# Key jobs in pairs over four banks, value products on four quadrants, and a shorter ending, in a perceiver block with 64 experts

## The chip, the cores and the metric

The kernel runs on one core of a Trainium2 chip, in one launch. Its time is the device time in microseconds. TensorE (PE) does matrix products into PSUM banks, its weight loads are listed as PEld; VectorE (DVE), ScalarE (ACT) and GpSimd (POOL) work on the results, SyncE (SP) issues most DMAs. Each engine runs its own instruction list in order and waits on semaphores.

## The reference

All data are fp32. There are 16 sequences of 64 tokens of width 512, so 1024 tokens.

```python
x = x + xattn(layernorm(x), ctx)      # 16 heads of 32; keys and values from ctx (128 wide); causal
x = x + attn(layernorm(x))            # 20 heads: q_a (192) -> rms -> q_b; kv_a (128 + 64 rope) -> rms
                                      # -> kv_b; head 192 + 64 rope wide, values 64 wide; causal
x = x + moe(layernorm(x))             # softmax over 64 experts, top 6 of 64, capacity 128,
                                      # expert: silu(gate) * up, width 192; plus a shared expert of width 384
```

Only the first 64 rows of each context are read, since both attentions see 64 keys.

## The kernel before

The 1024 tokens are eight tiles of 128 (two sequences each). The work of the first two attentions is one list of steps, `STEPS`, written out by hand: `first_steps()`, then `period(t)` for each tile t, then `last_steps()`. In period t the second attention of tile t runs beside the first attention of tile t+1 and the projections of tile t+2. Every engine walks the same list and takes its part of each step, so the list sets the order on each of them.

A step is a job (PE fills a PSUM bank, ACT or DVE copies it out), a score unit ("S": PE makes scores, DVE adds the mask, takes the row maximum and subtracts it, ACT takes the exponential), a rest ("R": DVE sums and inverts, POOL multiplies), or a norm. Jobs take the `JB` = 5 job banks in turn: job n waits for the copy of job n-5. The names: `xT`, `k`, `q`, `v`, `o` are the first attention's; `x2T`, `a`, `aT`, `v2_*`, `o2` the second's; `M0` to `M4` fold the query and key weights of 20 heads into one product, once; `K0` to `K4` make the keys of two head pairs each from the latent, with 6 matmuls per bank over 128 rows and 6 over 64 rows for the rope part (lines 1026 and 1031 of PE; each fp32 product shows as two MATMULs); `T*` transposes probabilities, `A*` multiplies them with values (line 1050), two banks each, x copied by ACT and y by DVE; `x3T`, `g*`, `u*`, `d*`, `gl*`, `gt*`, `rk*` belong to the experts' input, the shared expert and the routing.

A product smaller than 128x128 uses a tile of the array: the profile gives rows*columns. In the value products head parity `par` picks the rows of the array and the output rows:

```python
at, cols = par * DV, m * P + b * SQ
```

so that only the tiles (0, 0) and (64, 64) of 64x64 are used, for both sequences b.

The experts then run two at a time: tokens gathered from DRAM, turned, gate and up products (line 1121), down products (lines 1134 and 1137), scaling by DVE (line 835), and an indirect DMA by POOL that adds the rows into `sums[0]` (even experts) or `sums[1]` (odd). The last expert, 63, is not added by DMA: PE multiplies one-hot matrices `last_tokens` with its output (line 1162), and the ending adds both sums and that product and stores the result by tiles.

Of the kernel before, what the change touches and what calls it, by code (L numbers as in the profile page):

```python
# [8 lines left out]
TOK = B * SQ  # L9
# [79 lines left out]
def first_steps():  # L89

    o = norm(0, "ln1") + job(0, "k", "v", "xT", "q") + norm(1, "ln1")
    o += score(0, "a0") + both(0, "M0") + rest(0, "a0") + score(0, "a1") + both(0, "M1") + rest(0, "a1")
    o += job(0, "Ta0") + both(0, "Aa0") + job(1, "xT", "k") + job(0, "Ta1") + both(0, "Aa1") + job(1, "v") + both(0, "M2")
    o += job(0, "o") + norm(0, "ln2") + job(1, "q") + both(0, "M3") + job(0, "x2T", "a") + both(0, "M4") + job(0, "aT")
    return o


def period(t):
# [29 lines left out]
    o += job(t, "v2_2") + score(t, "b2") + both(t, "Ab0") + job(t, "Tb1") + rest(t, "b2")  # L128
    if nxt:
        o += job(t + 1, "a")  # L130
    else:
        o += job(t, "gl0")
    o += both(t, "Ab1")
    if pre:
        o += job(t + 2, "xT", "k") + job(t, "Tb2") + job(t + 2, "q") + both(t, "Ab2") + job(t + 1, "aT")
    elif nxt:
        o += job(t, "g00", "Tb2", "g01") + job(t + 1, "aT") + both(t, "Ab2") + job(t, "g02")
    else:
        o += job(t, "u00", "Tb2", "gt0") + [("exps", 0, t)] + job(t, "u01") + both(t, "Ab2") + job(t, "u02") + [("top", 0, t)]
# [34 lines left out]
def build(nc, x, ctxT, consts, wqT, wkvT, woutT, waT, lnw, mw, qrT, wvbT, woT,  # L174
# [5 lines left out]
    with hold:  # L180
# [80 lines left out]
        last_tokens = arena[:, mark:mark + NT * P].rearrange("p (a b) -> p a b", b=P)  # L261
# [36 lines left out]
        def at(s, i, k):  # L298
# [4 lines left out]
            "consts", "ctx", "x0", "x1", "x2", "wkv", "wq", "mw0", "mw1", "mw2", "mw3", "mw4", "wout", "wa", "qr",  # L303
# [13 lines left out]
        def bank_of(name, t):  # L317
            return job_bank[NTH["job"][name, t] % JB]

# [43 lines left out]
        odd_loaded = [sem(f"odd_loaded{h}") for h in range(2)]  # L363
# [10 lines left out]
        def _(sp):  # L374
            xt = x.rearrange("(t p) d -> p t d", p=P)
            for name, dst, src in (
                    ("consts", cst[:], consts), ("x0", x_all[:, 0], xt[:, 0]), ("ctx", ctxT_all, ctxT), ("wkv", WkvT, wkvT),
                    ("wq", WqT, wqT.rearrange("(k p) n -> p k n", p=P)), ("x1", x_all[:, 1], xt[:, 1]),
                    ("mw0", mw_all[:, 0], mw[0]), ("mw1", mw_all[:, 1], mw[1]),
# [58 lines left out]
            sp.wait_ge(added[1][0], 16 * (E // 2 - 1))  # L438
            for h in range(2):
                half = slice(h * NT // 2, (h + 1) * NT // 2)  # L440
                sp.dma_start(odd_sums[:, half], sums[1][h * TOK // 2:(h + 1) * TOK // 2].rearrange("(t p) d -> p t d", p=P)
                             ).then_inc(odd_loaded[h][0], 16)
                sp.wait_ge(added[0][0], 16 * E // 2)
                for t in range(h * NT // 2, (h + 1) * NT // 2):
                    sp.dma_start(x_all[:, t], sums[0][t * P:(t + 1) * P]).then_inc(even_loaded[t][0], 16)
# [7 lines left out]
        def _(pool):  # L453
# [60 lines left out]
            for e in range(E - 1):  # L514
                if e + G + LEAD < E:
                    gather(e + G + LEAD)
                add(e)
# [3 lines left out]
        def _(act):  # L521
# [6 lines left out]
            def step(kind, name, t):  # L528
# [14 lines left out]
                elif kind == "job":  # L543
                    if name[0] == "A" and name[3] == "x":
                        m, bank = pairs_of(name[1:3]), bank_of(name, t)
                        if name[1] == "a":
                            of = slice(m.start // 2, m.stop // 2)
                            to(cT[0:P // 2, of], bank[0:P // 2, 0:2 * P].rearrange("p (a b) -> p a b", b=P))
                        else:
                            to(c2T[0:DV, m.start:m.stop], bank[0:DV, 0:len(m) * P].rearrange("p (a b) -> p a b", b=P))  # L550
# [74 lines left out]
        def _(dve):  # L625
            for n in ("consts", "x0"):
                dve.wait_ge(loaded[n][0], 16)
# [11 lines left out]
            def step(kind, name, t):  # L639
# [27 lines left out]
                elif kind == "S":  # L667
# [6 lines left out]
                    else:  # L674
                        scores = s_all[:, banks.start:banks.stop, 0:len(m) * SQ].rearrange("p r (m k) -> p r m k", k=SQ)
                        dst, shape = row.rearrange("p (m r k) -> p r m k", r=2, k=SQ), [P, 2, len(m), SQ]
                    wait_unit(dve, scores_ready, name, t)
# [12 lines left out]
                elif kind == "job":  # L690
# [4 lines left out]
                    elif name[0] == "A" and name[3] == "y":  # L695
                        m = pairs_of(name[1:3])
                        if name[1] == "a":
                            of = slice(m.start // 2, m.stop // 2)
                            to(cT[P // 2:, of], bank[P // 2:, 0:2 * P].rearrange("p (a b) -> p a b", b=P))
                        else:  # L700
                            to(c2T[DV:, m.start:m.stop], bank[DV:, 0:len(m) * P].rearrange("p (a b) -> p a b", b=P))
# [151 lines left out]
            first, token = small[:, 32:40], idx_w[:, 0, E - 1:E]  # L853
            for t in range(NT):
                last = nc.vector.tensor_scalar(first[:, t:t + 1], token, float(-1 - t * P), None, ALU.add)
            last.then_inc(last_known[0], 1)
            dve.wait_ge(last_known[0], 1)
            for t in range(NT):
                last = nc.vector.tensor_scalar(last_tokens[:, t], cst[:, C_IOTA:C_IOTA + P], first[:, t:t + 1], None, ALU.is_equal)
# [367 lines left out]
```

## Time and profile before

| | before |
|---|---|
| median of 3 runs | 840.64 us (838.96 to 841.6) |
| profiled execution, time | 841.3 us |
| profiled execution, span | 837.9 us |
| busy: PE, DVE, ACT, POOL | 794.2, 389.7, 250.7, 256.3 us |
| mean granted TensorE clock | 0.993 of full |
| attention and routing | until 511 us |
| experts | 511 to 813.4 us |
| ending | 813.4 to 837.9 us |

The span runs from the first to the last instruction. Busy time is a share of work, not of what bounds: the rows further down say what each engine waited for in which stretch.

### The profile page before, as it was taken

What the parts mean: (1) busy time and instruction counts of PE and PEld (TensorE: products, weight loads), DVE (VectorE), ACT (ScalarE), POOL (GpSimd) and SP (SyncE); (2) the same over time, 40 slices, a digit from 0 to 9 for tenths busy, and PEclk for the clock granted to TensorE, in tenths of its full rate; (3) what the DMA queues carried; (4) which work ended last, traced back from release to release, by engine and by line L of the source; (5) the groups of instructions that cost most, each with busy time, mean ns of one, the idle gap of its engine ahead of it and who ended that gap; (6) DMA issues with size and microseconds to landing.
All of it is one profiled execution on the core that took longest, in us unless ns stands there. A gap on an engine that the chain in (4) does not pass through costs nothing.

```text
span 837.9 us, 15760 instructions
## 1 busy us (share of the span) xinstructions
PE 794.2 (95%) x6176; PEld 560.3 (67%) x6176; DVE 389.7 (47%) x875; ACT 250.7 (30%) x470; POOL 256.3 (31%) x221
## 2 busy tenths in 40 slices
PE   4899999999999999999999999999999999999981
PEld 3667677776767767675754566887777776777750
DVE  1557374664737567463446852343322332323324
ACT  2335244362525426244220301222222222212200
POOL 2200212111121211210002413556555655555530
PEclk9999999999999999999999999999999999999997
DMA  8741000000000000030000707999999999999858
GB/s 338 282 158 70 1 14 2 14 2 13 2 2 14 1 13 3 17 117 1 13 1 13 275 1 275 362 333 330 328 328 333 331 325 317 332 333 330 276 109 283
DMA packets 46918, 131.86 MB, mean 157 GB/s; under 512 B 8690, under 2 KB 10226, under 8 KB 46864
## 3 DMA queue, kind: packets, MB, share of 16 engines
q1 hardware_dynamic: 32672, 106.16, 34.1%
q0 software_dynamic: 14192, 24.94, 13.0%
q8 instruction: 39, 0.64, 0.3%
q14 instruction: 15, 0.12, 0.0%
HBM read 114.53 MB, written 24.90 MB: 166 GB/s over the span
## 4 chain that ended last, share of the span: by engine, by line
PE 73%; DMA 20%; DVE 2%; issue 2%; SPq 1%; ACT 0%; POOL 0%; DVEq 0%; POOLq 0%; ACTq 0%
DMA sums<-arena 10%; PE s_all L1121 9%; PE job_bank L948 8%; DMA arena<-experts_w 8%; PE job_bank L1026 7%; PE job_bank L983 5%; PE job_bank L1031 4%; PE job_bank L1050 4%; PE job_bank L922 3%; PE job_bank L917 3%; PE job_bank L1134 3%; PE job_bank L927 2%; PE job_bank L991 2%; PE job_bank L940 2%; PE job_bank L954 2%
## 5 line engine op out<-in xcount | busy, mean ns | idle before, releaser
L1121 PE MATMUL s_all<-arena 128*128 128x128 f32 x1536 | 183.0, 276 | 4.3 <-DMA arena<-experts_w 3.2
L1121 PEld LDWEIGHTS s_all<-arena 128*128 128x128 f32 x1536 | 176.5, 192 | 7.2 <-issue 3.8
L501 POOL DMA_INDIRECT sums<-arena x63 | 99.9, 1586 | 121.5 <-DVE arena L835 79.5
L463 POOL TENSOR_TENSOR arena<-arena,rden 128x512 f32<-128x512 f32 (+1 forms) x40 | 38.3, 956 | 320.5 <-DVE rden L689 320.5
L532 ACT COPY arena<-job_bank 128x512 f32<-128x512 f32 (+4 forms) x146 | 72.0, 501 | 84.4 <-PE job_bank L917 26.4
L643 DVE COPY arena<-job_bank 128x384 f32<-128x384 f32 (+4 forms) x120 | 67.4, 571 | 41.5 <-PE job_bank L1050 26.9
L492 POOL DMA_INDIRECT arena<-x3n_rows,arena x64 | 67.1, 1049 | 41.2 <-issue 35.7
L614 ACT ACTIVATE arena<-s_all 64x384 f32<-64x384 f32 x64 | 30.9, 483 | 143.7 <-PE s_all L1121 143.7
L604 ACT COPY arena<-job_bank 128x512 f32<-128x512 f32 x64 | 37.4, 585 | 121.4 <-PE job_bank L1107 121.4
L835 DVE TENSOR_SCALAR arena<-job_bank,arena 128x512 f32<-128x512 f32 x64 | 45.1, 746 | 55.2 <-PE job_bank L1137 33.3
L948 PE MATMUL job_bank<-arena 128*128 128x512 f32 x160 | 70.0, 592 | 0.0
L1026 PEld LDWEIGHTS job_bank<-arena 128*128 128x128 f32 x480 | 57.3, 192 | 12.9 <-issue 12.7
L1026 PE MATMUL job_bank<-arena 128*128 128x128 f32 x480 | 62.7, 281 | 0.0
L1134 PE MATMUL job_bank<-arena 128*128 128x512 f32 x128 | 60.3, 594 | 1.4 <-issue 1.4
L948 PEld LDWEIGHTS job_bank<-arena 128*128 128x128 f32 x160 | 30.0, 190 | 35.4 <-issue 35.4
L822 DVE TENSOR_TENSOR arena<-arena,s_all 64x256 f32<-64x256 f32 x32 | 13.5, 423 | 84.9 <-ACT arena L614 84.8
L542 ACT ACTIVATE arena<-arena 128x512 f32<-128x512 f32 (+1 forms) x40 | 23.5, 588 | 74.2 <-DVE arena L684 74.2
L1107 PEld LDWEIGHTS job_bank<-cst,arena 128*128 128x128 f32 x256 | 28.4, 141 | 25.2 <-issue 24.9
L983 PE MATMUL job_bank<-x3nT,arena 128*128 128x512 f32 x96 | 43.6, 600 | 0.0
L744 DVE TENSOR_TENSOR x_all<-x_all,job_bank 128x512 f32<-128x512 f32 x16 | 11.0, 687 | 68.3 <-PE job_bank L948 59.1
L471 POOL TENSOR_TENSOR arena<-arena,cst 128x512 f32<-128x512 f32 x32 | 32.3, 1042 | 33.4 <-ACT arena L532 33.4
L825 DVE TENSOR_TENSOR arena<-arena,s_all 64x128 f32<-64x128 f32 x32 | 9.3, 290 | 69.8 <-ACT arena L614 69.8
(127 smaller groups left out, 1081.7 us busy)
## 6 DMA issues: line engine op xcount, KB each, us to landing
arena<-experts_w SPq DMA_DIRECT2D x64, 640.0 KB, 11.2
arena<-experts_w SPq DMA_DIRECT2D x64, 512.0 KB, 8.0
arena<-mw SPq DMA_DIRECT2D x5, 960.0 KB, 15.4
arena<-woT SPq DMA_DIRECT2D x1, 2560.0 KB, 11.4
sums<-arena SPq DMA_DIRECT2D x8, 256.0 KB, 10.4
x3n_rows<-arena SPq DMA_DIRECT2D x8, 256.0 KB, 2.0
sums<-x_all SPq DMA_DIRECT2D x2, 1024.0 KB, 9.2
arena<-sums SPq DMA_DIRECT2D x2, 1024.0 KB, 6.7
```

The costliest lines, as they stand in the source:

```text
L463: nc.gpsimd.tensor_tensor(p, p, rden[:, n % 3, 0:heads].unsqueeze(2).to_broadcast([P, heads, SQ]), ALU.mult).then_inc(norm_done[0], 1)
L492: nc.gpsimd.indirect_dma_start(gx[:, e % G], None, x3n_rows, bass.IndirectOffsetOnAxis(row_of[:, e:e + 1], 0), bounds_check=TOK - 1, oob_i ...
L501: nc.gpsimd.indirect_dma_start(sums[e % 2], bass.IndirectOffsetOnAxis(row_of[:, e:e + 1], 0), eo[:, e % G], None, bounds_check=TOK - 1, oo ...
L532: copies(nc.scalar.copy(dst, bank_of(name, t)[:, :] if src is None else src), name, t)
L604: nc.scalar.copy(gxT[:, r % 2], turn_bank[r % 2][:, :]).then_inc(gxT_copied[0], 1)
L643: copies(nc.vector.tensor_copy(dst, bank_of(name, t)[:, :] if src is None else src), name, t)
L835: nc.vector.tensor_scalar(eo[:, r % G], eo_bank[r % 2][:, :], w, None, ALU.mult).then_inc(eo_ready[0], 1)
L948: last = mm(bank[:, :], c2T[:, k], WoT[:, k], start=k == 0, stop=k == MH // 2 - 1)
L983: last = mm(bank[:, :], w[:, k, m * P:(m + 1) * P], x3nT[:, k, h * 512:(h + 1) * 512], start=k == 0, stop=k == KD - 1)
L1026: mm(bank[par][:, of], MT[:, m + par, of], klT, start=c == 0, stop=False)
L1121: last = mm(gu_bank[r % 2][:, m * P:(m + 1) * P], w[:, k, m], gxT[:, r % 2, k * P:(k + 1) * P], start=k == 0, stop=k == KD - 1)
L1134: mm(eo_bank[par][:, :], hid_e[:, (2 * q + par) % 4, 0:P], w_pair[q][:, of:of + D], start=True, stop=False)
```

## The change

- The first loads are x0, the first tile of ctx, wkv, then consts; the rest of ctx comes after mw0. DVE and PE wait for consts only where they use it.
- M2 is moved ahead of Ta0, and x2T of tile 0 ahead of M3.
- K0 and K1, and K2 and K3, are made together in four banks: all products over 128 rows, then those over 64. In the period Ta0 comes ahead of R a1, and K3 ahead of Ta1; at the end of a period xT, k, Tb1 and a stand between Ab0 and Ab1, and q, Tb2, aT ahead of Ab2.
- In the value products the second sequence's output goes to the other half of the output rows, so that all four quadrants are used; each copy is done in two pieces.
- Experts 62 and 63 both skip the adding DMA and go through PE; sums are loaded by tiles, sums[0] after expert 60's add, sums[1] after 61's; both sums are added first and the product last.

```diff
-    o += score(0, "a0") + both(0, "M0") + rest(0, "a0") + score(0, "a1") + both(0, "M1") + rest(0, "a1")
-    o += job(0, "Ta0") + both(0, "Aa0") + job(1, "xT", "k") + job(0, "Ta1") + both(0, "Aa1") + job(1, "v") + both(0, "M2")
-    o += job(0, "o") + norm(0, "ln2") + job(1, "q") + both(0, "M3") + job(0, "x2T", "a") + both(0, "M4") + job(0, "aT")
+    o += score(0, "a0") + both(0, "M0") + rest(0, "a0") + score(0, "a1") + both(0, "M1") + rest(0, "a1") + both(0, "M2")
+    o += job(0, "Ta0") + both(0, "Aa0") + job(1, "xT", "k") + job(0, "Ta1") + both(0, "Aa1") + job(1, "v")
+    o += job(0, "o") + norm(0, "ln2") + job(1, "q") + job(0, "x2T") + both(0, "M3") + job(0, "a") + both(0, "M4") + job(0, "aT")
...
-    o += both(t, "K0")
     if nxt:
-        o += rest(t + 1, "a0") + score(t + 1, "a1")
-    o += both(t, "K1")
+        o += rest(t + 1, "a0")
+    o += both(t, "K0", "K1")
+    if nxt:
+        o += score(t + 1, "a1")
     if t:
         o += job(t - 1, "x3T")
     if nxt:
-        o += rest(t + 1, "a1") + job(t + 1, "Ta0")
-    o += job(t, "v2_0") + score(t, "b0") + both(t, "K2")
+        o += job(t + 1, "Ta0") + rest(t + 1, "a1")
+    o += job(t, "v2_0") + score(t, "b0") + both(t, "K2", "K3")
     if nxt:
         o += job(t + 1, "Ta1")
-    o += rest(t, "b0") + both(t, "K3")
+    o += rest(t, "b0")
...
+    o += job(t, "v2_2") + score(t, "b2") + both(t, "Ab0")
+    if pre:
+        o += job(t + 2, "xT") + rest(t, "b2") + job(t + 2, "k") + job(t, "Tb1") + job(t + 1, "a") + both(t, "Ab1")
+        o += job(t + 2, "q") + job(t, "Tb2") + job(t + 1, "aT") + both(t, "Ab2")
+    elif nxt:
+        o += job(t, "g00") + rest(t, "b2") + job(t, "Tb1") + job(t + 1, "a") + both(t, "Ab1") + job(t, "g01", "Tb2") + job(t + 1, "aT")
+        o += both(t, "Ab2") + job(t, "g02")
     else:
-        o += job(t, "u00", "Tb2", "gt0") + [("exps", 0, t)] + job(t, "u01") + both(t, "Ab2") + job(t, "u02") + [("top", 0, t)]
+        o += job(t, "gl0") + rest(t, "b2") + job(t, "Tb1", "u00") + both(t, "Ab1") + job(t, "gt0", "Tb2") + [("exps", 0, t)]
+        o += job(t, "u01") + both(t, "Ab2") + job(t, "u02") + [("top", 0, t)]
...
-                    at, cols = par * DV, m * P + b * SQ
+                    at, cols = (par + b) % 2 * DV, m * P + b * SQ
...
+        def values(name, t, par, b):
+            m, half, q = pairs_of(name[1:3]), (par + b) % 2 * DV, slice(b * SQ, (b + 1) * SQ)
+            dst, of = (cT, slice(m.start // 2, m.stop // 2)) if name[1] == "a" else (c2T, slice(m.start, m.stop))
+            src = bank_of(name, t)[half:half + DV, 0:(of.stop - of.start) * P].rearrange("p (a t) -> p a t", t=P)
+            return dst[par * DV:(par + 1) * DV, of, q], src[:, :, q]
...
+            def keys(t, first, count):
+                n = NTH["job"][f"K{first}x", t]
+                loads("qr")
+                wait_copied(pe, ("aT", t), *(n + k - JB for k in range(2 * count)))
+                bank = [job_bank[(n + k) % JB] for k in range(2 * count)]
+                for k, dst in enumerate(bank):
+                    for c in range(3):
+                        of = slice(c * P, (c + 1) * P)
+                        mm(dst[:, of], MT[:, 2 * first + k, of], klT, start=c == 0, stop=False)
+                for j in range(count):
+                    for c in range(3):
+                        of = slice(c * P, (c + 1) * P)
+                        for par in range(2):
+                            rows = slice(par * DR, (par + 1) * DR)
+                            last = mm(bank[2 * j + par][:, of], QRT[rows, first + j, of], krT[rows], start=False, stop=c == 2)
...
-            sp.wait_ge(added[1][0], 16 * (E // 2 - 1))
-            for h in range(2):
-                half = slice(h * NT // 2, (h + 1) * NT // 2)
...
+            sp.wait_ge(added[0][0], 16 * (E // 2 - 1))
+            for t in range(NT):
+                sp.dma_start(x_all[:, t], sums[0][tokens(t)]).then_inc(even_loaded[t][0], 16)
+                if t == 1:
+                    sp.wait_ge(added[1][0], 16 * (E // 2 - 1))
+                for k in range(2) if t == 1 else range(t, t + 1) if t else ():
+                    sp.dma_start(odd_sums[:, k], sums[1][tokens(k)]).then_inc(odd_loaded[k][0], 16)
...
-                mm(last_bank[t][:, :], last_tokens[:, t], eo[:, (E - 1) % G], start=True, stop=True).then_inc(last_filled[0], 1)
+                mm(last_bank[t][:, :], last_tokens[:, 0, t], eo[:, (E - 2) % G], start=True, stop=False)
+                mm(last_bank[t][:, :], last_tokens[:, 1, t], eo[:, (E - 1) % G], start=False, stop=True).then_inc(last_filled[0], 1)
```

## Rows read from the trace of the kernel before

**Rows 1.** The page: busy time of each engine.

```profile
PE 794.2 (95%) x6176; PEld 560.3 (67%) x6176; DVE 389.7 (47%) x875; ACT 250.7 (30%) x470; POOL 256.3 (31%) x221
```

**Rows 2.** Busy time by stretch: us and busy per engine, clock, DMA share, GB/s.

```profile
199.50:248.90 49.40, 49.13 (x473) 34.36 (x472) 29.52 (x64) 21.50 (x40) 8.83 (x9) 1.00 0.02 7
...
813.40:837.90 24.50, 7.10 (x16) 2.96 (x16) 10.10 (x16) 0.00 (x0) 1.55 (x1) 0.75 0.81 266
```

**Rows 3.** Chain that ended last, 0 to 56 us: start, us, what.

```profile
9.08 2.04 PE job_bank L899 x8
...
13.03 0.83 PE job_bank L911 x4
...
46.04 0.72 issue
```

**Rows 4.** Busy time by stretch: the DMA rate in the first microseconds.

```profile
2.00:4.00 2.00, 0.00 (x0) 0.00 (x0) 0.00 (x0) 0.00 (x0) 0.00 (x0) 1.00 0.89 322
4.00:6.00 2.00, 0.00 (x0) 0.00 (x0) 0.88 (x2) 0.46 (x1) 0.00 (x0) 1.00 0.64 206
```

**Rows 5.** Instructions in order of time, 0 to 42 us.

```profile
5.54 1.28 ACT L536 ACT_TABLE_LOAD   x1 [5.54 <-DVE small L655]
```

**Rows 6.** TensorE's waits, 0 to 511 us: total, times, longest.

```profile
PE job_bank L1050 <- DVE arena L643: 3.0, 2, 2.0
...
PE job_bank L954 <- POOL arena L463: 0.5, 1, 0.5
```

**Rows 7.** Chain that ended last, one period, 199 to 252 us.

```profile
201.46 1.53 PE job_bank L1026 x12
203.00 0.87 PE job_bank L1031 x12
...
207.28 0.59 PE job_bank L911 x4
...
208.31 1.01 PE job_bank L940 x8
209.32 0.86 PE s_all L1075 x8
210.18 0.59 PE s_all L1079 x8
...
213.76 1.34 PE job_bank L1026 x12
...
215.97 0.60 PE job_bank L1050 x32
...
228.36 0.93 PE job_bank L1050 x32
...
239.16 0.61 PE job_bank L1050 x16
```

**Rows 8.** Instructions in order of time, 199 to 250 us: DVE and ACT.

```profile
201.51 0.69 DVE L680 TENSOR_TENSOR arena<-s_all,cst 128x512 f32<-128x512 f32 x1 [0.26 <-PE s_all L1066]
...
203.68 0.63 ACT L542 ACTIVATE arena<-arena 128x512 f32<-128x512 f32 x1 [0.32 <-DVE arena L684]
...
208.31 0.69 DVE L688 TENSOR_REDUCE den<-arena 128x8 f32<-128x512 f32 x1 [0.23 <-ACT arena L542]
208.54 0.59 ACT L532 COPY x3nT<-job_bank 128x512 f32<-128x512 f32 x1
...
209.15 0.64 DVE L643 COPY arena<-job_bank 128x512 f32<-128x512 f32 x1
```

**Rows 9.** Instructions in order of time near the end.

```profile
808.22 1.55 POOL L501 DMA_INDIRECT sums<-arena  x1 [0.30 <-issue]
...
813.48 1.10 PE L1162 MATMUL job_bank<-arena 128*128 128x512 f32 x2 [1.61 <-DVE arena L835]
```

**Rows 10.** Chain that ended last, 800 to 838 us: its last piece.

```profile
833.43 1.20 DVE x_all L873 x2
```

**Rows 11.** Busy time by stretch: two microseconds of the ending.

```profile
832.00:834.00 2.00, 0.00 (x0) 0.00 (x0) 2.00 (x5) 0.00 (x0) 0.00 (x0) 0.50 1.04 400
```

**Rows 12.** Instructions in order of time, 535 to 562 us.

```profile
546.51 1.87 DVE L859 TENSOR_SCALAR arena<-cst,small 128x128 f32<-128x128 f32 x8
```

More of the change, by code:

```diff
@@ L302, in build @@
         loaded = {n: sem(f"loaded_{n}") for n in (
-            "consts", "ctx", "x0", "x1", "x2", "wkv", "wq", "mw0", "mw1", "mw2", "mw3", "mw4", "wout", "wa", "qr",
+            "consts", "ctx0", "ctx", "x0", "x1", "x2", "wkv", "wq", "mw0", "mw1", "mw2", "mw3", "mw4", "wout", "wa", "qr",
             "wvb", "wo", "lnw", "gate", "sg", "su", "sd")}
@@ L376, in _ @@
             for name, dst, src in (
-                    ("consts", cst[:], consts), ("x0", x_all[:, 0], xt[:, 0]), ("ctx", ctxT_all, ctxT), ("wkv", WkvT, wkvT),
+                    ("x0", x_all[:, 0], xt[:, 0]), ("ctx0", ctxT_all[:, 0:P], ctxT[:, 0:P]), ("wkv", WkvT, wkvT), ("consts", cst[:], consts),
                     ("wq", WqT, wqT.rearrange("(k p) n -> p k n", p=P)), ("x1", x_all[:, 1], xt[:, 1]),
-                    ("mw0", mw_all[:, 0], mw[0]), ("mw1", mw_all[:, 1], mw[1]),
+                    ("mw0", mw_all[:, 0], mw[0]), ("ctx", ctxT_all[:, P:TOK], ctxT[:, P:TOK]), ("mw1", mw_all[:, 1], mw[1]),
                     ("wout", WoutT, woutT.rearrange("(k p) n -> p k n", p=P)), ("mw2", mw_all[:, 2], mw[2]),
@@ L544, in step @@
                     if name[0] == "A" and name[3] == "x":
[L545 to L550, printed above, removed]
+                        wait_filled(act, name, t)
+                        for b in range(2):
+                            dst, src = values(name, t, 0, b)
+                            last = nc.scalar.copy(dst, src)
+                        copies(last, name, t)
                     elif name[0] == "M" and name[2] == "x":
@@ L625, in _ @@
         def _(dve):
-            for n in ("consts", "x0"):
-                dve.wait_ge(loaded[n][0], 16)
+            dve.wait_ge(loaded["x0"][0], 16)
             links = [0]
@@ L676, in step @@
                         dst, shape = row.rearrange("p (m r k) -> p r m k", r=2, k=SQ), [P, 2, len(m), SQ]
+                    if n == 0:
+                        dve.wait_ge(loaded["consts"][0], 16)
                     wait_unit(dve, scores_ready, name, t)
@@ L695, in step @@
                     elif name[0] == "A" and name[3] == "y":
[L696 to L701, printed above, removed]
+                        wait_filled(dve, name, t)
+                        for b in range(2):
+                            dst, src = values(name, t, 1, b)
+                            last = nc.vector.tensor_copy(dst, src)
+                        copies(last, name, t)
                     elif name[0] == "M" and name[2] == "y":
@@ L895, in one_bank @@
                 if name == "k":
-                    loads("ctx", "wkv")
+                    loads("ctx0" if t == 0 else "ctx", "wkv")
                     ready()
@@ L907, in one_bank @@
                     ln, src = {"xT": ("ln1", xn1), "x2T": ("ln2", xn2), "x3T": ("ln3", xn3)}[name]
+                    loads("consts")
                     ready()
@@ L1018, in two_banks @@
                                 last.then_inc(filled[(n + par) % JB][0], 1)
-                elif name[0] == "K":
-                    m = 2 * int(name[1])
-                    loads("qr")
-                    ready("aT")
-                    for par in range(2):
-                        for c in range(3):
-                            of = slice(c * P, (c + 1) * P)
-                            mm(bank[par][:, of], MT[:, m + par, of], klT, start=c == 0, stop=False)
-                    for c in range(3):
-                        of = slice(c * P, (c + 1) * P)
-                        for par in range(2):
-                            rows = slice(par * DR, (par + 1) * DR)
-                            last = mm(bank[par][:, of], QRT[rows, m // 2, of], krT[rows], start=False, stop=c == 2)
-                            if c == 2:
-                                last.then_inc(filled[(n + par) % JB][0], 1)
                 elif name[0] == "A":
@@ L1080, in scores @@
                 last.then_inc(scores_ready[0], 1)
-            pe.wait_ge(loaded["consts"][0], 16)
             for kind, name, t in STEPS:
@@ L1094, in _ @@
                         last.then_inc(table_filled[0], 1)
+                elif kind == "job" and name[0] == "K":
+                    if name in ("K0x", "K2x", "K4x"):
+                        keys(t, int(name[1]), 1 if name == "K4x" else 2)
                 elif kind == "job" and name[-1] == "x":
```

50 lines of the change are left out of this document (18 added, 32 removed).

## Prediction

> **What bounds the kernel now.** I read the page's first lines, then busy time by stretch, then the chain of work that ended last. TensorE (PE) is busy 95% of the span [rows 1]. In one attention tile (199.5 to 248.9 us) it is busy 49.13 of 49.40 us, DVE 29.52, ACT 21.50: PE is the bound there and the others have room [rows 2]. The reader should see that a saving elsewhere is worth nothing in that stretch unless PE waits for it. PE does not set the pace at the two ends: at the start its first matmul waits until 9.08 us for `wkv` [rows 3], and in the last 24.5 us it is busy 7.10 [rows 2], while sums are loaded, added and stored. So I price three places: the start, PE's own time in eight attention periods, and the tail. Each price is against the profiled execution (span 837.9, time 841.3, which is 0.66 above the median of 840.64).
>
> **Start.** Before, 360+256+512+512 KB go out up to `wkv`, and PE starts when it has landed, at 9.08 [rows 3]. Now x0, one tile of ctx (64 KB) and wkv come first: 832 KB, 0.85 MB. The stretches 2 to 4 and 4 to 6 us moved 0.64 and 0.41 MB [rows 4], so this is delivered by about 5.8: the first matmul comes 3.2 us earlier. What is late next is the layer norm: ACT waits for `consts`, now fourth (1.22 MB, about 7.2 us by the same slices and the 400 GB/s of [rows 11]), then loads its table (1.28 us [rows 5]) and does 0.3+0.2+0.55 us of std, reciprocal and norm: 9.7 us. PE's k and v take 13.03-9.08 = 3.95 us [rows 3] and end at about 9.8, so `xT`, at 13.03 before, starts at about 9.9. Gain 3.1; bounds 2.0 (consts later) and 3.3. `wq`, `mw0`, `mw1` and the rest of ctx are behind fewer or the same bytes and were not waited for, so their moves cost nothing; if that cover goes, mw2, wanted some 10 us earlier than before, would be first to be late: 7.0 MB stand in the queue up to it, at 400 GB/s 18 us after 2.5, so by 21, and it is wanted at 23.
>
> **First steps.** PE waited 3.0 us in two waits for DVE's copies of Ta0 and Ta1 [rows 6]. Ta0's copy stood behind the softmax of a1 on DVE, and Aa0 on PE behind that copy. Now PE makes M2 (2.35 us) while DVE does that softmax; then come DVE's copy of M2y (0.7) and of Ta0 (0.64), of which PE waits for about 0.9 where it waited 2.0. The second wait stays. x2T moved ahead of M3 gives `a` its copy in time: the 0.72 before it [rows 3] goes. Gain 1.1+0.6 = 1.7; bounds 0.5 and 3.
>
> **Keys in four banks.** A block of 12 full-array matmuls takes 1.34 us after full-array work and 1.53 after tiled work; 12 row-tiled ones take 0.87, of which six pairs at 0.112 are 0.67 [rows 7]. So a change of tile shape costs 0.19 and 0.20. K0 and K1 were F,R, scores, F,R; now F,F,R,R, scores: two changes less, 0.39. K2, Ta1, K3 becomes K2, K3, Ta1: one change less (0.20). Per period 0.59, for seven periods, 0.78 in the last: 4.9 us. The new wait is for four free banks at once, and behind it on PE is everything. For K2/K3 the third bank is x3T's, whose copy is queued on ACT behind the exponential of the score unit a1. From the end of S a1 on PE: DVE's three passes of 0.69, then exp 0.63, then the copy 0.59 [rows 8], with gaps about 3.6 us; PE has x3T, Ta0, v2_0 and S b0, 0.59+0.45 (four at 0.112)+1.01+0.86+0.59 = 3.5 us to do [rows 7]. A wait of 0.15 in six periods.
>
> With K3 gone from behind Ta1, Aa1 follows Ta1 by one job only. DVE copies K3y (384 columns, some 0.55 by the 0.64 for 512), then Ta1 (0.64 [rows 8]): ready 1.46 us after K3 ends, PE wants it at 1.26: 0.2 lost. DVE then does R b0 (0.68+0.2), the statistics (as long, 0.9), ACT the std (0.3), and both copy four half-size pieces: `o` can start at 4.7 us, where PE would at 4.38. So 0.32 in all, in seven periods, and whatever Aa0/Aa1 gain on PE is swallowed here. Ab2 follows Tb2 by 0.44 us of aT, the copy needs 0.55: 0.1 in six periods. Sum of new waits: 0.9+2.2+0.6 = 3.7 us; bounds 0 (if my hand timing is too pessimistic) and 8 (twice it).
>
> **Value products in four quadrants.** Before, Ab0 (32 matmuls, 64x64 tiles, 64 columns) takes 0.93: on two tiles that is 16 rounds of 0.058. Ab2 with 16 takes 0.61 [rows 7], 0.47 and a change of shape. The second batch half now writes the other column half, so four tiles have work in turn. What four tiles do at once is in the same view: the score products of line 1079, eight matmuls of 256 columns on four 64x64 tiles, take 0.59, change of shape included, where two 128x64 tiles need 0.86 for eight without one [rows 7]: 0.43 net, half. If the value products follow, 32 take 0.47: 0.46 saved on Ab0 and on Ab1, 0.23 on Ab2, 1.15 per period, 9.2 us over eight. Lower bound 0, upper 9.2 (what Aa gains goes into the wait above). The copies double in number (64x256 instead of 64x512, about 0.16 us more in all per engine and job); Ab0's are covered by PE's next work (xT or gl0), Ab1's by q; if that cover went, each would cost its 0.16. DVE has 20 us to spare per period [rows 2].
>
> What the rows say of small matmuls in a row: 32 on 64x32 tiles take 0.60 us, 19 ns each [rows 7], so starts alone need not hold 32 above 0.60. The Trainium skill, "TensorE: Matmul & The Clock Gate", section "Wait — 56ns, not 53.3ns?", has starts never closer than about 25 ns, which would leave Ab0 at 0.80, an estimate: 2.6 us over eight periods in place of 9.2, and a time of 825.6. The trace disagrees with that floor.
>
> **Last period.** gl0 moves ahead of Tb1, which waited 0.5 for POOL [rows 6]: gain 0.5. The rest of the reordering there only exchanges PE work with PE work.
>
> **Tail.** Before, SP waits for expert 62's add, then loads in two halves; the last DVE add ends at 834.63 and the last store is done at 837.9, 3.3 later [rows 10]. Now experts 62 and 63 both go through PE: 16 fp32 products instead of 8, each 0.86 (the 16 matmuls of the eight before took 7.10 us [rows 2]): from 813.48 [rows 9] to 827.3. Loads of sums[0] can begin when expert 60's add has landed (about 811.8), those of sums[1] when 61's has, issued at 808.22 [rows 9], landed 813.3. They are 4.2 MB; at 400 GB/s [rows 11] 10.5 us, so at 824 to 825 they are ahead of PE. DVE's two adds per tile (1.38) fit in PE's 1.72. The last tile: 827.3+0.1+0.69 = 828.1, its store ends 3.2 later, 831.3. Gain 6.6, and one POOL add less. If DMA holds only 300 GB/s, 6.3 MB take 21 us from 812: 833, gain 5. Upper bound 7.5. DVE makes 16 comparisons instead of 8 once after expert 7: 1.87 us more [rows 12], covered by PE's gate products of the next expert (2.7 us), since its hidden result is wanted two experts on.
>
> **Sum.** 3.1+1.7+4.9+9.2+0.5+6.6-3.7 = 22.3: a time of 819.0, 818.4 against the median. I say 819.
>
> **Rivals.**
> 1. The value products do not speed up (weight loads or starts are the limit, 29 ns each now). The mechanism: two quadrants in the same rows of the array take turns, so that four give no more than two. For: no row of 64x64 tiles with 64 columns goes faster. Against: line 1079, where they did not take turns. All else stands: 22.3-9.2 = 13.1, 828. The Trainium skill, the same page, Part 3, says that a weight load overlaps a running matmul only if it is for another row group, which is this rival.
> 2. The waits for four banks and for Ta1 are twice or three times my sum, because ACT's table loads (1.28 each [rows 5]) fall into them: 4 to 7 us more, 823 to 826. For: ACT and DVE work in a fixed order. Against: 20 us of slack per period.
> 3. The waits are none, since DVE gets its work earlier too: 815.
> 4. Slower: ACT's in-order queue becomes PE's bound in each period at the K2/K3 wait. It must exceed 22.3+3.7 us over seven periods, 3.7 us each, to lose everything; that is the whole x3T chain again, e.g. if scores a1 were read a full unit late. Nothing shows it: 850 at twice that.
> 5. No net change: only the tail gains what the waits lose; needs rival 1 and 13 us of waits.
>
> **How the numbers follow.** Chances: forecast 0.53, rival 1 0.20, rival 2 0.15, rival 3 0.08, rival 4 0.02, rival 5 0.02. 813 to 829 holds forecast, 1, 2 and 3 with the bounds of start and tail, less their far ends. About 0.3% (2.5 us) is what can be told from no change: faster 0.96, same 0.02, slower 0.02.
>
> **What would show it.** Right: first matmul at 5.8; the 24 matmuls of a key block in 2.9 and 1.5 us; Ab at 0.47 for 32; PE waits of 0.1 to 0.3 before K2, Aa1, o and Ab2 in each period; period 48.2 instead of 49.3 us; final products one row of 32 ending 14 us after expert 63; last store 3.3 us after the last add. Wrong: an Ab group of 0.8 or more (rival 1); new entries over 5 us in PE's waits on ACT or DVE (rival 2); loads of sums that end after PE (tail).

## The result and the profile after

| | before | after |
|---|---|---|
| median on the same chip | 840.46 us (838.96 to 841.6, 4 runs) | 817.52 us (816.75 to 819.73, 4 runs) |
| ratio | | 0.9732, 95% interval 0.9708 to 0.9757 |
| span of the profiled execution | 837.9 us | 815.4 us |

The forecast was 819.0. The span fell by 22.5 us, and the chain of waits gives marks by which to split it. The first `xT` is where the start ends, the first `aT` where the first steps end, the first gate product of the experts ends the attention, the first product of the last experts starts the ending:

| stretch | before | after | gain | forecast |
|---|---|---|---|---|
| start, until `xT` of tile 0 | 13.03 | 10.68 | 2.35 | 3.1 |
| `xT` to `aT` of tile 0 | 39.23 | 36.46 | 2.8 | 1.7 |
| `aT` to the first expert product | 458.8 | 447.6 | 11.2 | 10.9 |
| experts | 302.4 | 302.1 | 0.3 | 0 |
| ending | 24.4 | 18.6 | 5.8 | 6.6 |

The 10.9 are 4.9 + 9.2 + 0.5 - 3.7. The 0.3 of the experts is no gain that can be told: in the traces below the same stretch takes 302.1 to 303.6. The page's busy times answer to [rows 1]:

```profile
PE 784.1 (96%) x6192; PEld 548.5 (67%) x6192; DVE 405.5 (50%) x923; ACT 261.4 (32%) x511; POOL 254.9 (31%) x220
```

PE has 10.1 us less to do, although its 16 matmuls more make it 6.9 us busier in the ending (13.97 against 7.10, below): 17.0 less elsewhere. Nearly all of it lies between the first `aT` and the experts, before and after (start, end, length, then PE busy, clock, DMA share, GB/s):

```profile
52.26:511.07 458.81, 454.23 (x3829) 1.00 0.11 36
47.14:494.75 447.61, 438.27 (x3828) 1.00 0.11 37
```

PE's work falls by 16.0 us there, and its idle time grows by 4.8, from 4.6 to 9.3. The same by stretch (start, end, length, then PE, PEld, DVE, ACT, POOL busy, clock, DMA share, GB/s), one attention tile and the ending, answers to [rows 2]:

```profile
239.20:287.50 48.30, 47.16 (x473) 32.51 (x472) 31.54 (x69) 22.74 (x45) 8.83 (x9) 1.00 0.02 7
796.80:815.40 18.60, 13.97 (x32) 6.00 (x32) 10.59 (x16) 0.00 (x0) 0.00 (x0) 0.94 0.88 317
```

In the attention tile PE now idles for 1.14 us where it idled for 0.27: part of what its work lost came back as waits. The chain of this period answers to [rows 7]:

```profile
241.12 2.88 PE job_bank L1052 x24
243.99 1.54 PE job_bank L1058 x24
...
250.04 0.09 issue
250.12 2.92 PE job_bank L1052 x24
253.04 1.59 PE job_bank L1058 x24
...
254.65 1.25 DVE arena L646 x2
255.91 0.04 issue
255.95 0.46 PE job_bank L1039 x32
...
258.88 0.19 issue
...
269.55 0.26 ACT arena L553
269.81 0.01 issue
269.82 0.38 ACT arena L553
270.20 0.14 issue
270.33 2.82 PE job_bank L931 x8
273.15 0.62 PE job_bank L1039 x32
...
277.80 0.43 DVE arena L646
278.24 0.04 issue
278.28 0.46 PE job_bank L1039 x16
```

Read it from the top. The two pairs of key jobs are 4.42 and 4.51 us for 48 matmuls each; two single jobs would be 4.8. The piece `issue` of 0.09 is the wait for four banks. The copies of K3y and Ta1 on DVE (1.25) stand between Ta1 and Aa1. `o` waits 0.19 (in three other periods 0.03 to 0.10) behind the copies of Aa1. Then the chain leaves PE: ACT's two copies of Ab0 are what `a` (line 931) waits for, and DVE's copy of Tb2 is what Ab2 waits for. Both Aa and Ab are shorter: 0.46 for Aa1, where [rows 7] had 0.60 for a group of as many, and 0.62 for Ab1 with its change of tile shape, which was 1.08 in the same chain.

TensorE's waits between 0 and 495 us (total, times, longest) answer to [rows 6]:

```profile
PE job_bank L1039 <- DVE arena L646: 4.4, 10, 0.8
PE job_bank L931 <- ACT arena L553: 1.3, 6, 0.3
```

The ending, DVE in order of time, answers to [rows 10]; the first row is the first addition, the last ones the last:

```profile
799.88 0.69 DVE L873 TENSOR_TENSOR arena<-arena,x_all 128x512 f32<-128x512 f32 x1 [3.19 <-DMA arena<-sums]
...
809.80 0.69 DVE L876 TENSOR_TENSOR x_all<-arena,job_bank 128x512 f32<-128x512 f32 x1
810.41 0.68 DVE L873 TENSOR_TENSOR arena<-arena,x_all 128x512 f32<-128x512 f32 x1
811.20 0.69 DVE L876 TENSOR_TENSOR x_all<-arena,job_bank 128x512 f32<-128x512 f32 x1
```

PE's products run from 796.83 for 13.97 us, to 810.80. DVE ends 1.09 later and the last store 3.51 after that: 18.6 in all. By the trace's landing times the last load of sums landed at 809.97. The first store, issued at 804.00, landed at 810.03, so after all the loads, and six more followed it at 0.6 to 0.7 us each.

### The profile page after: what moved, and what is told of

It is laid out like the page before. It is cut to its first block, busy times and chain, and to the rows that moved or that the text cites. A ratio compares the mean times of both kernels' runs of the same rounds, so it can differ in the third digit from the quotient of the medians.

```text
span 815.4 us, 15889 instructions
## 1 busy us (share of the span) xinstructions
PE 784.1 (96%) x6192; PEld 548.5 (67%) x6192; DVE 405.5 (50%) x923; ACT 261.4 (32%) x511; POOL 254.9 (31%) x220
## 4 chain that ended last, share of the span: by engine, by line
PE 68%; DMA 21%; DVE 4%; issue 3%; ACT 1%; POOL 1%; SPq 0%; POOLq 0%; DVEq 0%; ACTq 0%
DMA sums<-arena 16%; PE job_bank L952 9%; PE s_all L1132 8%; PE job_bank L1052 7%; PE job_bank L987 5%; PE job_bank L1058 4%; PE job_bank L921 4%; PE job_bank L926 4%; DMA arena<-experts_w 3%; PE job_bank L931 3%; PE job_bank L944 3%; PE job_bank L995 3%; PE job_bank L1145 3%; PE s_all L1083 2%; PE s_all L1074 2%
## 5 line engine op out<-in xcount | busy, mean ns | idle before, releaser
L468 POOL TENSOR_TENSOR arena<-arena,rden 128x512 f32<-128x512 f32 (+1 forms) x40 | 38.3, 957 | 327.2 <-DVE rden L694 327.2
L537 ACT COPY arena<-job_bank 128x512 f32<-128x512 f32 (+3 forms) x106 | 55.4, 530 | 62.1 <-PE job_bank L921 21.0
L839 DVE TENSOR_SCALAR arena<-job_bank,arena 128x512 f32<-128x512 f32 x64 | 45.1, 746 | 54.7 <-PE job_bank L1148 36.5
L1052 PEld LDWEIGHTS job_bank<-arena 128*128 128x128 f32 x480 | 56.0, 192 | 10.5 <-issue 10.1
L1052 PE MATMUL job_bank<-arena 128*128 128x128 f32 x480 | 59.0, 278 | 0.3
L646 DVE COPY arena<-job_bank 128x384 f32<-128x384 f32 (+1 forms) x80 | 46.8, 593 | 22.6 <-PE job_bank L1058 13.2
L1118 PE MATMUL job_bank<-cst,arena 128*128 128x128 f32 x256 | 40.3, 281 | 1.8 <-DVE x_all L745 1.1
## 6 DMA issues: line engine op xcount, KB each, us to landing
arena<-experts_w SPq DMA_DIRECT2D x64, 640.0 KB, 10.9
arena<-woT SPq DMA_DIRECT2D x1, 2560.0 KB, 11.2
sums<-arena SPq DMA_DIRECT2D x8, 256.0 KB, 10.5
```

Of the source, the lines that this page charges most:

```text
L468: nc.gpsimd.tensor_tensor(p, p, rden[:, n % 3, 0:heads].unsqueeze(2).to_broadcast([P, heads, SQ]), ALU.mult).then_inc(norm_done[0], 1)
L537: copies(nc.scalar.copy(dst, bank_of(name, t)[:, :] if src is None else src), name, t)
L646: copies(nc.vector.tensor_copy(dst, bank_of(name, t)[:, :] if src is None else src), name, t)
L839: nc.vector.tensor_scalar(eo[:, r % G], eo_bank[r % 2][:, :], w, None, ALU.mult).then_inc(eo_ready[0], 1)
L1052: mm(dst[:, of], MT[:, 2 * first + k, of], klT, start=c == 0, stop=False)
L1118: last = nc.tensor.transpose(turn_bank[r % 2][:, k * P:(k + 1) * P], gx[:, r % G, k * P:(k + 1) * P], ident)
```

## Experiments

Each kernel differs from the one before or after the change only by what is said above its diff; the diffs are excerpts. Times compare with runs of the kernel before on the same chip. Four experiments have a single run. Runs of one kernel differ by up to 5.8 us (838.81 to 844.61 in ten runs of the kernel before), so these four are read by their stages and not by their totals. Where a stage is compared, it is by the marks of the table above.

### Value products back on two quadrants

From the kernel after. The copies are in one piece again as well, and the first attention's products go back in the same way.

```diff
...
-                                    at, cols = (par + b) % 2 * DV, m * P + b * SQ
+                                    at, cols = par * DV, m * P + b * SQ
```

> The changed kernel with one thing undone: value products on two quadrants only, each bank copied in one piece. If the quadrants carry the gain (my theory), Ab0 and Ab1 go back from 0.47 to 0.93 us and Ab2 from 0.23 to 0.47, 1.15 us a period, 9.2 over eight; what Aa loses is hidden in the waits before Aa1 and o, which shrink: 826 us, 8 to 9 above the changed kernel. If the order of jobs and the pairs of keys carry the gain (rival), at most 2 us above it, 819.

Measured: 827.55 us (824.88 to 829.06), ratio to before 0.9829 (0.9799 to 0.9860). `aT` to experts took 454.9 us, 7.3 more than after, in a period 0.6 to 0.9 more. The chain of one of its periods has the three Ab groups:

```profile
273.06 0.93 PE job_bank L1041 x32
...
278.49 1.08 PE job_bank L1041 x32
...
284.07 0.68 PE job_bank L1041 x16
```

These are the durations of the kernel before (Ab2 is 0.61 in its chain); the four quadrants bring them to 0.62 (Ab1) and 0.46 (Ab2). In the rows in order of time, overlap at the ends counted, Ab0 is 0.64 after and 1.11 before. The three differences are 0.47, 0.46 and 0.22: 1.15 a period, 9.2 in all, the forecast's term to the tenth. Of it 7.3 arrive: the wait of `a` (1.3 in the list after) is absent here. Aa0 and Aa1 take 0.67 each here and 0.46 after, but Aa1 idles 0.27 for DVE's copy here and 0.49 after, so Aa0's gain goes into that wait, as the forecast had it.

### The four quadrants alone, in the old order

From the kernel before, with the copies in two pieces, again in both attentions.

```diff
...
-                                    at, cols = par * DV, m * P + b * SQ
+                                    at, cols = (par + b) % 2 * DV, m * P + b * SQ
```

> The kernel before with only the value products on four quadrants and copies in two pieces. Theory: Ab gives 1.15 us a period and Aa0 with Aa1 (1.33 us before, two groups of 0.46 after) up to 0.4 more, since in the old order nothing waits behind them: 9 to 12 us faster, 829 to 831. Rival, order and key pairs carry it: 839 to 840.5, and the second copy piece shows as a wait.

Measured: 836.74 us (834.4 to 838.72), ratio 0.9932 (0.9910 to 0.9955): half of what was expected. `aT` to experts 454.6, only 4.2 less than before. The profiled execution had a granted clock of 0.91 between 10 and 50 us, ahead of this stretch, so its span is not compared. TensorE's waits, 0 to 507 us, tell where the rest went:

```profile
PE job_bank L959 <- POOL arena L470: 4.6, 8, 1.0
...
PE job_bank L959 <- DVE arena L763: 3.0, 6, 0.5
PE job_bank L1055 <- ACT arena L539: 1.7, 7, 0.3
```

The first, 0.5 in all before [rows 6], is now in every period. Tb1 stands behind Ab0 at once and needs the product that POOL makes for R b1, and POOL waits for DVE, whose queue has a norm and copies ahead of those sums. With Ab0 0.47 us shorter, PE reaches Tb1 before its input. The second is Tb2, five jobs behind `a`, so it needs the bank that DVE's scaling of `a` (line 763) frees. The third is Aa1 behind ACT's copies. PE's busy time in this stretch fell by 12.1 us (454.2 to 442.1, Aa's share included) and its idle time grew by 7.9 (4.6 to 12.5). So the quadrants save the work on PE here too, and the old order of steps turns about two thirds of it into waits. In the changed order xT and k stand between Ab0 and Tb1, and q between Ab1 and Tb2. That is why the parts do not add up: the order and the key pairs without quadrants bring 3.9 us (458.8 to 454.9), the quadrants alone 4.2, both 11.2.

### Key jobs one at a time

From the kernel after.

```diff
-                    if name in ("K0x", "K2x", "K4x"):
-                        keys(t, int(name[1]), 1 if name == "K4x" else 2)
+                    if name[2] == "x":
+                        keys(t, int(name[1]), 1)
```

> The changed kernel in its own order, but each key job is made by itself: full, row-tiled, full, row-tiled. Theory: two more changes of tile shape per pair, 0.19 + 0.20 us, two pairs in eight periods: 6.2 us, less the 0.1 us wait for four banks in six periods: 823. Rival: the gain of pairing comes from elsewhere (order), then within 1 us of 817.5.

Measured: 823.70 us (823.11 to 826.23), ratio 0.9800 (0.9774 to 0.9827). `aT` to experts 453.45, 5.85 more than after; a period is 48.9 us instead of 48.15. The chain of one period, K0 and K1:

```profile
242.77 1.53 PE job_bank L1052 x12
244.31 0.87 PE job_bank L1058 x12
245.18 1.53 PE job_bank L1052 x12
246.71 0.87 PE job_bank L1058 x12
```

That is 4.80 against 4.42 in the pair: two changes of tile shape, 0.19 each. K2 and K3 lose the same. In the forecast the second pair saved one change only, as Ta1 had stood between K2 and K3 and gave one anyway; by that count the term is 4.9, and by this one, in the new order, 5.85. Nothing here speaks against either.

### The ending alone

From the kernel before, with the new ending (experts 62 and 63 through PE, loads by tiles, both sums added first).

```diff
-            for e in range(E - 1):
+            for e in range(E - 2):
...
-                mm(last_bank[t][:, :], last_tokens[:, t], eo[:, (E - 1) % G], start=True, stop=True).then_inc(last_filled[0], 1)
+                mm(last_bank[t][:, :], last_tokens[:, 0, t], eo[:, (E - 2) % G], start=True, stop=False)
+                mm(last_bank[t][:, :], last_tokens[:, 1, t], eo[:, (E - 1) % G], start=False, stop=True).then_inc(last_filled[0], 1)
```

> The kernel before with only the new ending (experts 62 and 63 through TensorE, loads by tiles). Theory: the tail from the first last product to the end goes from 24.4 to 18.6 us as in the changed kernel: 5.9 us faster, 834.6. Rival: the shorter tail there came with the rest of the change (DMA state, clock), then under 4 us.

Measured: 835.36 us (832.91 to 837.7), ratio 0.9936 (0.9913 to 0.9958). From its first final product at 812.86 to its end at 831.1 are 18.2 us, where before had 24.4. The busy time of that stretch:

```profile
812.86:831.10 18.24, 13.97 (x32) 5.96 (x32) 10.41 (x16) 0.00 (x0) 0.00 (x0) 1.00 0.94 335
```

The shorter ending comes without the other parts of the change, and at the full granted clock.

### The sequences as outer loop

From the kernel after: all products of sequence 0, then all of sequence 1, still on four quadrants.

```diff
-                    for m in range(len(pairs)):
-                        for b in range(2):
+                    for b in range(2):
+                        for m in range(len(pairs)):
```

> The changed kernel with the same quadrants but another order of the value products: all of the first sequence, then all of the second, so that two quadrants have work at a time. Theory: what counts is that neighbouring products sit on four quadrants; then Ab0 and Ab1 are back near 0.93 us although all four quadrants are used, and the aT-to-experts stretch grows from 447.6 to about 455 us as with two quadrants. Rival: the array itself looks far enough ahead, or the gain is in fewer repeats per quadrant: Ab stays at 0.47.

Measured: 821.75 us (one run; before on that chip 843.67); `aT` to experts 450.7, 3.1 more than after and 4.3 less than on two quadrants. In the chain of one period Ab0, which has no change of shape ahead of it, and Ab1:

```profile
269.54 0.76 PE job_bank L1039 x30
...
274.99 0.91 PE job_bank L1039 x30
```

After, Ab1 was 0.62. The stretch lies between what the two theories expected (455, or 447.6 unchanged). The same quadrants are used equally often, and only the order of neighbours differs. So the gain needs matmuls for different quadrants close behind each other. With long stretches on two of them part of the gain stays, for which the runs show no cause.

### Tb2 ahead of q

From the kernel after: DVE's copy of Tb2 then has q (3.6 us on PE) to hide behind. In period 6 Tb2 goes ahead of g01 in the same way.

```diff
-        o += job(t + 2, "q") + job(t, "Tb2") + job(t + 1, "aT") + both(t, "Ab2")
+        o += job(t, "Tb2") + job(t + 2, "q") + job(t + 1, "aT") + both(t, "Ab2")
```

> The changed kernel with Tb2 put ahead of q (g01 in period 6), so that its copy has 3.6 us to be done before Ab2. If the wait of Ab2 for DVE is real cost: 0.2 to 0.4 us less in each of seven periods, 1.5 to 2.8 us in all, period 47.9. If it only hides POOL's product for b2 (rival), a new wait of Tb2 for POOL takes its place and nothing is gained.

Measured: 815.29 us (one run); `aT` to experts 446.2, 1.4 less than after, just under the 1.5 to 2.8 expected. This stage repeats closely: it is 447.6 in all four traces with the order of the kernel after (two of the kernel itself, adds ahead, wkv first) and 446.2 in both with Tb2 ahead of q. The end of the period in its chain:

```profile
272.15 0.37 PE job_bank L958 x2
272.52 3.57 PE job_bank L921 x32
276.09 0.44 PE job_bank L935 x4
276.53 0.39 PE job_bank L1039 x16
```

There is no DVE piece between q and Ab2 any more, where the chain after has 0.43 at 277.80. From the start of q or Tb2 to the end of Ab2 are 4.77 us, where after has 4.97 (273.77 to 278.74). The forecast had allowed 0.1 for this wait, and it is worth 0.2 in a period: small, and free to have by exchanging two jobs.

### DVE's sums one tile ahead

From the kernel after: the ending adds both sums of tile t before the product of tile t-1.

```diff
-            for t in range(NT):
-                dve.wait_ge(even_loaded[t][0], 16)
...
+            for t in range(NT + 1):
+                if t < NT:
+                    dve.wait_ge(even_loaded[t][0], 16)
...
+                if t:
+                    dve.wait_ge(last_filled[0], t)
```

> The changed kernel with DVE adding the two sums one tile ahead of the tile it finishes. In the changed kernel the last product is ready at 810.8 but the last add starts at 811.20, since DVE does that tile's other add first. Theory: 0.4 us less between the first last product and the end (18.6 to 18.2). Rival: the stores bound the end (DMA busy all through), then no change.

Measured: 819.44 us (one run); the ending is 18.8 us against 18.6. No gain shows. Eight traces with the ending of the kernel after (after itself, its repetition, and six experiments) have 18.1 to 18.9, so the expected 0.4 would be hard to see in one. Its DVE, in order of time:

```profile
802.09 0.69 DVE L874 TENSOR_TENSOR arena<-arena,x_all 128x512 f32<-128x512 f32 x1 [3.40 <-DMA arena<-sums]
803.77 0.69 DVE L874 TENSOR_TENSOR arena<-arena,x_all 128x512 f32<-128x512 f32 x1 [1.00 <-DMA arena<-sums]
...
812.93 1.28 DVE L878 TENSOR_TENSOR x_all<-arena,job_bank 128x512 f32<-128x512 f32 x2
```

DVE waited 5.0 us for loads of sums in three waits, then had no pause to speak of until 814.21, although PE was done at 812.8. DVE's sixteen additions of 0.69 are 11 us, and they begin with the first landing, so a late first load is carried to the end.

### wkv first

From the kernel after: wkv, ctx0, x0 in place of x0, ctx0, wkv.

> The changed kernel with wkv issued first, then ctx0, then x0. My prediction took loads to land in the order of issue at the full rate, which gave 5.8 us for wkv where 6.6 was measured. If they are served in order (forecast's model), wkv alone (0.5 MB) lands at about 4.5 and the first matmul starts at 4.7. If transfers issued later share the engines with it (rival), issuing it 0.9 us earlier moves it by about 0.9: first matmul at 5.8. xT comes earlier by the same unless the layer norm, x0 now third, is late.

Measured: 817.88 us (one run). PE in order of time at the start:

```profile
4.70 2.08 PE L902 MATMUL job_bank<-arena 128*128 128x128 f32 x8 [4.70 <-DMA arena<-ctxT]
6.71 1.98 PE L907 MATMUL job_bank<-arena 128*64 128x256 f32 x8
10.22 0.63 PE L915 MATMUL job_bank<-cst,arena 128*128 128x128 f32 x4 [1.54 <-DVE arena L668]
```

PE starts 2 us earlier than after (6.73) and then waits 1.5 us for the layer norm, because x0 came later. `xT` starts at 10.22 and not at 10.68, which is less than the spread of the first landings between executions (below). Here the layer norm is late (done at 10.08); in the kernel after it was done at 8.71 and PE's own `k` and `v` set the start of `xT`. The first matmul came at 4.70, as the model of landing in the order of issue has it. But x0, third here, landed at 6.70, 2.0 us after ctx0, where its 0.26 MB would take 0.65 at the 400 GB/s of [rows 11]. So that model fails for the third load, which is where wkv stands in the kernel after. The other orders of the three were not tried.

### The changed kernel again, and a version with what helped

The first is the kernel after, unchanged. The second has Tb2 ahead of q, DVE's sums one tile ahead, and five tiles of `sums[0]` loaded, instead of two, before SyncE waits for expert 61's add:

```diff
-                if t == 1:
+                if t == 4:
...
-                for k in range(2) if t == 1 else range(t, t + 1) if t else ():
+                for k in range(5) if t == 4 else range(t, t + 1) if t > 4 else ():
```

> The changed kernel once more, on the chip of the combined one, to compare the two directly: ratio to the kernel before 0.973, in every theory.

> The changed kernel with three edits: Tb2 ahead of q, DVE's sums one tile ahead, and the first five tiles of sums[0] loaded before SP waits for the add of expert 61 (two in the changed kernel). The ending is bound by DMA, as the run with the adds ahead showed, so an earlier load is what it needs: about 2.3 us of SP's waiting become loads, 0.5 to 1.5 us less from the first last product to the end. With 1.4 us from Tb2: 2 to 3 us below the changed kernel of the same call, 815. Rival: the five loads compete with the add of expert 61 that all wait for, the tail stays at 18.6 or grows, and only the 1.4 us are left.

Measured side by side, five runs each: the changed kernel 819.03 us (816.96 to 820.71), ratio 0.9737 (0.9714 to 0.9760); the combined version 815.75 us (815.07 to 816.58), ratio 0.9702 (0.9682 to 0.9721). The medians differ by 3.3 us, 0.4%; the two intervals touch, but each of the five runs of the combined version is faster than each of the changed kernel. By stage, its attention takes 446.2 us and not 447.6, its ending 18.0 and not 18.6. That is 2.0 of the 3.3; on the stages that hold the rest no edit bears. SyncE and DVE in its ending:

```profile
793.25 2.23 SPq L446 DMA_DIRECT2D x_all<-sums  x5
...
809.91 1.27 DVE L878 TENSOR_TENSOR x_all<-arena,job_bank 128x512 f32<-128x512 f32 x2
```

Its last addition ends at 811.18, 1.48 after PE's last product (1.09 in the kernel after), and its last store 2.5 later instead of 3.5. Its last load of sums landed 12.3 us after PE's first final product, in the kernel after 13.1. That is in line with loads that are out of the queue's way sooner, but 18.0 is only just below the 18.1 to 18.9 of the eight traces above, so the gain in the ending is not shown. It is the fastest version of this study.

The second trace of the unchanged kernel shows how much the first steps vary. Its `xT` and `q` of tile 0, and then this `q` in the kernel after:

```profile
10.42 1.06 PE job_bank L915 x4
12.24 5.38 PE job_bank L921 x32
...
12.21 3.82 PE job_bank L921 x32
```

The matmuls of the slow `q` start 0.21 us apart until 15.4 us and 0.11 apart from there on; the trace's record of the granted clock begins at 15.5, at full speed, where in the kernel after it begins at 11.0. (Ahead of its first entry the views print 1.00, so a window does not show this.) The `wkv` run has the same two paces inside one `q`, 0.21 where the record gives 0.50 (1.2 GHz, 12.6 to 16.0 us) and 0.11 at 1.00 (2.4 GHz). So the clock was at its lower level for longer here, and `xT` to `aT` took 38.3 us in place of 36.5. Four of the nine traces with the new first steps are of the longer kind (37.9 to 38.8), five of the shorter (36.3 to 36.8).

## Why the prediction was right

**The total.** 819.0 against 817.5, by a sum of 22.3 against a span that fell by 22.5. The attention part holds in its main terms, the two ends and the waits less well. That the total is right to 0.2 is partly luck: stage by stage the gains differ from the forecast by -0.75, +1.1, +0.3, +0.3 and -0.8.

**Value products: right.** 9.2 us of PE's work, as computed from line 1079's four quadrants, measured as 1.15 per period. The estimate by the Trainium skill, starts never closer than about 25 ns ("TensorE: Matmul & The Clock Gate", section "Wait — 56ns, not 53.3ns?"), would have left Ab0 at 0.80. The trace disagrees: 16 and 32 matmuls on 64x64 tiles take 0.39 (with Tb2 ahead of q) and 0.62, both with a change of shape, so that 16 more cost 0.23, 14 ns each, and Aa1's 32 on 64x32 tiles take 0.46, 14 ns each. In Ab0 of the kernel after four start 5 to 7 ns apart and the next four 36 to 39 ns later; in the kernel before two start 20 ns apart and the next two 39 ns later. So a round takes as long as before and holds four matmuls where it held two. Rival 1, that quadrants in the same rows take turns, falls with it: two quadrants cost 7.3 us more. The order of neighbours decides how much of the overlap is had, which nothing in the forecast said.

**Keys in four banks: right.** Pairing is worth 5.85 in the new order; the forecast's 4.9 counted from the old one. The wait for four banks is 0.09 against 0.15.

**New waits: the sum right, its parts not.** By the durations of its groups PE's work fell by 4.9 (keys), 9.2 (Ab) and 2.5 (Aa, from 0.60 and 0.67 to twice 0.46 in seven periods): 16.6, by its busy time 16.0. The last period's 0.5 was a wait for POOL, and it went. 11.2 arrived, so by the busy time 5.3 became new waits. The forecast took 3.7 off and let Aa's gain vanish besides: 6.2. In the trace, from `aT` on, line 1039 waits 2.9 us for DVE in eight waits and 0.9 in two with no releaser named, nearly all of it Aa1 at 0.4 to 0.5 a period, Ab2 at up to 0.17; `a` waits 1.3 in six. `o` waits 0.03 to 0.19 in four periods, and the key banks 0.09 in two. The wait of `a` is new against the forecast. It arises where ACT has the exponential of score unit b2 ahead of the two half-size copies of Ab0, of which the forecast said that they "are covered by PE's next work (xT or gl0)": xT, k and Tb1 do not cover them all for `a`. It was offset by fewer and shorter waits for four banks (forecast 0.15 in six periods, 0.9 in all; measured 0.3 with the 0.15 of tile 0) and behind Aa1. So the sum came out by terms that cancel, which is luck. Rivals 2 (waits two or three times as large) and 3 (none) fell by the same rows, rivals 4 and 5 with them.

**What the reordering was for: missed.** The forecast booked the new order as changes of tile shape saved and as waits. The quadrants alone in the old order gave 4.2, not 9.2. The order and the key pairs alone gave 3.9, both together 11.2, so 3.1 of it is had only by the two together. The step "9.2 saved" rests on the new order as much as on the quadrants, and the forecast did not see that a shorter Ab0 makes Tb1 wait for POOL in the old one.

**First steps: 1.7 forecast, 2.8 measured.** The waits for Ta0 and Ta1 fell from 3.0 [rows 6] to 1.6, by 1.4 where 1.1 were expected, the 0.72 before `a` [rows 3] went, and Aa0 and Aa1, 0.67 each before, take 0.46: 0.4 that the forecast had taken for swallowed. Both traces compared here have `q` of tile 0 at 3.82, so the clock is no part of the 2.8. In the second trace of the changed kernel, with the clock up later, the same stretch took 38.3, and only 0.9 of the gain was left.

**Start: 3.1 forecast, 2.35 measured.** The step that was off is the landing of `wkv`, "about 5.8". It was waited for until 6.73 in the profiled execution. In other executions with the same loads the first matmul came at 5.7 (Tb2 ahead), 5.9, 6.1, 6.5 and 7.2 (sequences outermost), so the value taken was near the early end of a spread of 1.5 us, which one trace of before could not show. With the old loads it came at 9.08, and at 8.4 and 8.5 in the two experiments that kept them, so the trace of before was at the late end of its own spread. Nor are the loads delivered one after the other at the full rate, as the sum took it: after, 277 and 329 GB/s in the stretches 2 to 4 and 4 to 6 us are 1.2 MB, and `wkv`, the end of the first 0.85 MB, had not landed. What was to be late next, the layer norm at 9.7, was done at 8.71 and did not count.

**Ending: 6.6 forecast, 5.8 measured.** The three terms, from the first final product: PE 13.97 against 13.8, DVE after PE 1.09 against 0.79, store 3.51 against 3.2. The chain of it begins at the loads, not at PE, as the ending's DVE rows show: the sentence "so at 824 to 825 they are ahead of PE" failed for the first tiles. That is 10.5 to 11.5 us after PE's first product, and the last load landed 13.1 us after it, still 0.8 ahead of PE's end. The first addition waited until 799.88, 3.05 us after PE's first product, and DVE's pitch of 1.4 us a tile, close to PE's 1.72, made up for it only at the end. Loads and stores together ran at 398 GB/s from 806 to 812 us, the level of [rows 11]. With earlier loads (combined version) the ending was 0.6 us shorter, which is not clear of its spread, with another order on DVE not shorter. What would set the end if loads were free was not tried.

## What to carry to other kernels

Where small matmuls use part of the array, count quadrants that have work in neighbouring instructions, and take the price from a group of the same trace that already uses all of them. Then ask of each shortened group what the next instruction in the order waits for: a saving of 0.5 us on PE is only had if DVE, ACT and POOL have their results half a microsecond earlier, and here the same shortened work gave 4.2 us in the old order of jobs and 7.3 in the new one. Group matmuls of one tile shape, and check for each wait whether the copy that covers it is really next in its engine's queue.

## What the runs showed of the hardware

- A change between full-array and row-tiled matmuls costs 0.19 us (4.80 against 4.42 us for 48 matmuls with two changes less); 5.85 us over eight tiles.
- 32 fp32 matmuls on 64x32 tiles with 64 columns take 0.46 us when both sequences write different quadrants, 0.67 when they don't; on 64x64 tiles 0.62 against 1.08, a change of tile shape included in both. With the sequences as outer loop 64x64 tiles take 0.91 with that change.
- The first loads of a launch land within a spread of 1.5 us between executions of the same order.
- The first products of a launch run at half the pace: `k` of tile 0 takes 2.04 us, the same job later 0.89. When the pace doubles differs between executions of one kernel, so `q` of tile 0 took 3.82 us in one and 5.38 in another.
- In the ending loads and stores share one queue at 383 to 406 GB/s (806 to 812 us), and the first store landed only after the last load (810.03 and 809.97), though it was issued 6.0 us earlier.
